# Attention masks moved to VectorE, q spread by transposes, relu into SBUF and the residual added by Pool

**Profiler page.** One profiled execution on the slowest core, in us unless ns is written; L12 is line 12 of the kernel. 1 busy time (PEld: TensorE's weight loads), 2 busy tenths in 40 slices (PEclk: granted clock), 3 DMA queues, 4 the chain that ended last, 5 costly groups with the idle time before them and its releaser, 6 DMA issues. The chain is left out here.

```text
span 2260.7 us, 26551 instructions
## 1 busy us (share of the span) xinstructions
PE 1598.5 (71%) x8464; PEld 1028.0 (45%) x8464; DVE 1474.6 (65%) x2779; ACT 1171.7 (52%) x1733; POOL 1387.8 (61%) x1395
## 2 busy tenths in 40 slices
PE   4767677767677767677767677767677767677753
PEld 3435455445355445455444455444455444455422
DVE  4467766666766667765667766667766667766555
ACT  3445654555654555554455654555654555654433
POOL 2566656766556766656765556766656765656661
PEclk9878888888888889889888889888888888988775
DMA  4256676676676677676676666676676676676565
GB/s 177 76 203 253 227 262 247 230 291 246 223 266 250 223 276 259 228 261 250 224 270 250 238 256 244 239 268 249 239 256 240 247 264 248 246 257 245 200 254 232
DMA packets 150109, 543.40 MB, mean 240 GB/s; under 512 B 18098, under 2 KB 18098, under 8 KB 133588
## 3 DMA queue, kind: packets, MB, share of 16 engines
q1 hardware_dynamic: 90756, 338.27, 40.5%
q0 software_dynamic: 57344, 202.93, 25.3%
q10 hardware_dynamic: 1872, 0.53, 0.2%
HBM read 271.59 MB, written 270.08 MB: 240 GB/s over the span
## 5 line engine op out<-in xcount | busy, mean ns | idle before, releaser
L891 PE MATMUL psC<-yst,mask 128*128 128x512 f32 x1024 | 661.9, 794 | 358.4 <-POOL mask L360 358.4
L874 PE MATMUL psY<-w_sb,h_sb 128*128 128x257 f16 x6144 | 734.1, 279 | 11.6 <-DVE h_sb L603 11.6
L874 PEld LDWEIGHTS psY<-w_sb,h_sb 128*128 128x128 f16 x6144 | 613.2, 100 | 158.9 <-issue 62.7
L891 PEld LDWEIGHTS psC<-yst,mask 128*128 128x128 f32 x1024 | 235.2, 247 | 687.0 <-POOL mask L360 451.0
L489 ACT ACTIVATE yst<-psY 128x514 f32<-128x514 f32 x256 | 151.1, 590 | 560.9 <-PE psY L874 507.9
L358 POOL TENSOR_SCALAR mask<-starts,rkf,yst 128x128 f32<-128x128 f32 x256 | 305.2, 1192 | 170.2 <-DVE junk_d L623 164.8
L369 POOL DMA_INDIRECT ysort<-yst,rank x256 | 324.4, 1267 | 69.7 <-issue 67.7
L348 POOL TENSOR_TENSOR qd<-ident,yst 128x512 f32<-128x512 f32 x64 | 94.9, 1483 | 383.8 <-ACT yst L489 383.8
L380 POOL DMA_INDIRECT gat<-tab,ri x256 | 268.0, 1047 | 95.8 <-issue 69.8
L623 DVE SCALAR_TENSOR_TENSOR junk_d<-qrow,yst,tie 128x1024 int8<-128x1024 f32 x256 | 324.0, 1284 | 0.0
L914 PE MATMUL psT<-ident,gat 128*128 128x128 f32 x1024 | 183.8, 317 | 197.0 <-DVE x_sb L672 166.5
(11 more groups left out here) (81 smaller groups left out, 1134.9 us busy)
## 6 DMA issues: line engine op xcount, KB each, us to landing
tab<-tb SPq DMA_DIRECT2D x128, 1032.0 KB, 3.9
tb<-ysort SPq DMA_DIRECT2D x128, 516.0 KB, 6.2
x_sb<-in_x_dram SPq DMA_DIRECT2D x128, 512.0 KB, 4.5
out_dram<-x_sb SPq DMA_DIRECT2D x128, 512.0 KB, 4.6
ysort<-yst,rank POOLq DMA_INDIRECT x256, 3.8
gat<-tab,ri POOLq DMA_INDIRECT x256, 6.1
gat<-in_adj_dram SPq DMA_DIRECT2D x4, 256.0 KB, 8.3
tab<-row SPq DMA_DIRECT2D x32, 2.0 KB
```

The lines of the kernel that those rows point to most:

```text
L874: step = nc.tensor.matmul(psY[:, t % 2, j, 0:WB], h_sb[:, hp, c, t * P:(t + 1) * P], w_sb[:, wp, c, j * WB:(j + 1) * WB], start=(c == 0 an ...
L891: step = nc.tensor.matmul(psC[:, i, :], mask[:, t % MB, i, :], yst[:, t, 1:O + 1], start=(t == 0), stop=(t == NT - 1))
```

**Old kernel.**

- time, median of 3 runs: 2261.87 us (2261.24 to 2264.44)
- the profiled execution: 2262.95 us, span 2260.7 us
- busy: TensorE, VectorE, ScalarE, Pool: 1598.5, 1474.6, 1171.7, 1387.8 us (71%, 65%, 52%, 61%)
- granted clock of TensorE, mean: 0.844
- q1 and q0, the DMA queues of the loads, stores and indirect transfers: 40.5% and 25.3% of 16 engines' span
- VectorE's residual additions: 256, 682 ns each, 174.6 us in all

**Reference program.**

```python
# x: (32, 512, 1024) f32; adj: (512, 512); wq, wk, bm: (512,)
def reference(x, adj, wq, wk, bm):
    h = jnp.maximum(_layernorm(x, axis=-1), 0.0)
    q = jnp.einsum('c,bcn->bn', wq, h)
    k = jnp.einsum('c,bcn->bn', wk, h)
    scores = q[:, None, :] + k[:, :, None]
    scores = jnp.where(scores > 0, scores, 0.01 * scores)
    att = jax.nn.softmax(scores, axis=-1)
    agg = jnp.einsum('bcn,bmn->bcm', h, att)
    out = jnp.einsum('oc,bcm->bom', adj, agg) + bm[None, :, None]
    return x + jax.nn.relu(out)
```

**Patch.** Where masks, q and the residual are computed.

The masks move from Pool to VectorE, and their buffer holds eight tiles instead of four. Q was spread by matmuls of ones with diagonal matrices that Pool had made; now TensorE transposes a broadcast column of q. Relu writes to a new two-slot SBUF buffer `res` instead of back to PSUM, so the transposes wait for relu and no longer for the addition, and Pool adds the residual instead of VectorE. All orders are new; ScalarE's is cut here.

```diff
--- before.py
+++ after.py
@@ -37,7 +37,7 @@
     P = 128
     CT, OT, NT = C // P, O // P, N // P
     XS = 4
-    MB = 4
...
         mask = sb("mask", [P, MB, 2, P], f32)
         starts = sb("starts", [P, P], f32)
-        qd = sb("qd", [P, 2, NT // 2, P], f32)
         w_sb = sb("w_sb", [P, 2, CT, WC], f16)
         ident = sb("ident", [P, P], f32)
         before = sb("before", [P, P], f32)
         after = sb("after", [P, P], f32)
         ones = sb("ones", [P, P], f32)
+        res = sb("res", [P, 2, 512], f32)
...
-            def q_diagonals(b, h):
-                pool.wait_ge(s_ev, b * NT + 4 * h + 4)
-                if b >= 1:
-                    pool.wait_ge(s_qb, 2 * (b - 1) + h + 1)
-                q = yst[:, 4 * h:4 * h + 4, QC:QC + 1].broadcast_to([P, 4, P])
-                i = ident[:, :].rearrange("p (a n) -> p a n", a=1).broadcast_to([P, 4, P])
-                nc.gpsimd.tensor_tensor(qd[:, h, :, :], i, q, ALU.mult).then_inc(s_qd, 1)
-
-            def masks(b, t):
-                n = b * NT + t
-                pool.wait_ge(s_rk, n + 1)
-                pool.wait_ge(s_u, b + 1)
-                if n == 0:
-                    pool.wait_ge(s_iota, 2)
-                if n >= MB:
-                    pool.wait_ge(s_C, n - MB + 1)
-                nc.gpsimd.tensor_scalar(mask[:, t % MB, 0, :], starts[:, :], rkf[:, t:t + 1], yst[:, t, U1C:U1C + 1],
-                                        ALU.is_gt, ALU.mult)
-                nc.gpsimd.tensor_scalar(mask[:, t % MB, 1, :], starts[:, :], rkf[:, t:t + 1], yst[:, t, U2C:U2C + 1],
-                                        ALU.is_le, ALU.mult).then_inc(s_mask, 1)
...
+            def add(b, g):
+                o, h = divmod(g, 2)
+                pool.wait_ge(s_relu, b * GROUPS + g + 1)
+                xt = x_sb[:, b % XS, o, h * 512:(h + 1) * 512]
+                nc.gpsimd.tensor_tensor(xt, res[:, g % 2, :], xt, ALU.add).then_inc(s_added, 1)
+
             for k in PERIODS:
-                if is_batch(k):
-                    for i in range(0, 2):
-                        masks(k, i)
-                    for i in range(0, 2):
+                if is_batch(k - 2):
+                    for i in range(5, 8):
+                        add(k - 2, i)
+                if is_batch(k - 1):
+                    for i in range(0, 5):
+                        gather(k - 1, i)
+                if is_batch(k):
+                    scatter(k, 0)
+                if is_batch(k - 1):
+                    gather(k - 1, 5)
+                if is_batch(k):
+                    for i in range(1, 3):
                         scatter(k, i)
-                    masks(k, 2)
-                if is_batch(k - 1):
-                    gather(k - 1, 0)
-                if is_batch(k):
-                    masks(k, 3)
-                if is_batch(k - 1):
-                    for i in range(1, 7):
-                        gather(k - 1, i)
-                if is_batch(k):
-                    masks(k, 4)
-                    for i in range(2, 8):
+                if is_batch(k - 1):
+                    gather(k - 1, 6)
+                if is_batch(k):
+                    scatter(k, 3)
+                if is_batch(k - 1):
+                    gather(k - 1, 7)
+                if is_batch(k):
+                    for i in range(4, 8):
                         scatter(k, i)
-                if is_batch(k - 1):
-                    gather(k - 1, 7)
-                if is_batch(k):
-                    for i in range(5, 8):
-                        masks(k, i)
                 if is_batch(k + 2):
                     inverse_root(k + 2)
-                if is_batch(k + 1):
-                    for i in range(0, 2):
-                        q_diagonals(k + 1, i)
+                if is_batch(k - 1):
+                    for i in range(0, 5):
+                        add(k - 1, i)
 
             def relu(b, g):
                 o = g // 2
                 act.wait_ge(s_T, b * GROUPS + g + 1)
-                nc.scalar.activation(psT[:, g % 2, :], psT[:, g % 2, :], ACT.Relu, bias=bias[:, o:o + 1],
+                if b * GROUPS + g >= 2:
+                    act.wait_ge(s_added, b * GROUPS + g - 1)
+                nc.scalar.activation(res[:, g % 2, :], psT[:, g % 2, :], ACT.Relu, bias=bias[:, o:o + 1],
                                      scale=out_scale[:, o:o + 1]).then_inc(s_relu, 1)
...
+                if is_batch(k - 2):
+                    relu(k - 2, 1)
+                if is_batch(k):
+                    y_row(k, 4)
+                if is_batch(k + 1):
+                    normalize(k + 1, 0)
+                if is_batch(k - 1):
+                    sign(k - 1, 6)
+                if is_batch(k - 2):
+                    relu(k - 2, 2)
+                if is_batch(k):
+                    y_row(k, 5)
+                if is_batch(k - 2):
+                    relu(k - 2, 3)
+                if is_batch(k - 1):
+                    sign(k - 1, 7)
+                if is_batch(k):
+                    y_row(k, 6)
+                if is_batch(k - 2):
+                    relu(k - 2, 4)
+                if is_batch(k):
+                    y_row(k, 7)
+                if is_batch(k + 1):
+                    h_hi(k + 1, 0)
+                if is_batch(k):
+                    for t in range(0, 2):
+                        q_row(k, t)
...
             def rank_of(b, t):
                 lo = N - P - P * t
+                if b >= 1:
+                    dve.wait_ge(s_mask, (b - 1) * NT + t + 1)
                 if b * NT + t >= 2:
                     dve.wait_ge(s_rk, b * NT + t - 1)
                 nc.vector.scalar_tensor_tensor(junk_d[:, t % 2, :], qrow[:, :], yst[:, t, QC:QC + 1], tie[:, lo:lo + N],
                                                ALU.subtract, ALU.is_gt, accum_out=rkf[:, t:t + 1]).then_inc(s_rk, 1)
+
+            def masks(b, t):
+                n = b * NT + t
+                dve.wait_ge(s_rk, n + 1)
+                dve.wait_ge(s_u, b + 1)
+                if n == 0:
+                    dve.wait_ge(s_iota, 2)
+                if b >= 1:
+                    dve.wait_ge(s_C, n - MB + 1)
+                nc.vector.tensor_scalar(mask[:, t % MB, 0, :], starts[:, :], rkf[:, t:t + 1], yst[:, t, U1C:U1C + 1],
+                                        ALU.is_gt, ALU.mult)
+                nc.vector.tensor_scalar(mask[:, t % MB, 1, :], starts[:, :], rkf[:, t:t + 1], yst[:, t, U2C:U2C + 1],
+                                        ALU.is_le, ALU.mult).then_inc(s_mask, 1)
...
-            def add(b, g):
-                o, h = divmod(g, 2)
-                dve.wait_ge(s_relu, b * GROUPS + g + 1)
-                xt = x_sb[:, b % XS, o, h * 512:(h + 1) * 512]
-                nc.vector.tensor_tensor(xt, psT[:, g % 2, :], xt, ALU.add).then_inc(s_added, 1)
 
...
             for k in PERIODS:
                 if k == -1:
                     w_lo()
                 if is_batch(k - 1):
                     sum_after(k - 1, 7)
+                if is_batch(k + 1):
+                    h_lo(k + 1, 0)
                 if is_batch(k):
                     q_and_k(k)
+                if is_batch(k - 1):
+                    table_rows(k - 1)
+                if is_batch(k):
                     for i in range(0, 2):
                         rank_of(k, i)
+                    for i in range(0, 2):
+                        masks(k, i)
+                    for i in range(2, 4):
+                        rank_of(k, i)
+                    for i in range(2, 4):
+                        masks(k, i)
                     rank_index(k, 0)
+                    rank_of(k, 4)
+                if is_batch(k + 1):
+                    h_lo(k + 1, 1)
+                if is_batch(k):
+                    masks(k, 4)
+                if is_batch(k + 1):
+                    for i in range(2, 4):
+                        h_lo(k + 1, i)
+                if is_batch(k):
+                    rank_index(k, 1)
+                    rank_of(k, 5)
+                    masks(k, 5)
+                    rank_index(k, 2)
+                if is_batch(k - 1):
+                    denominators(k - 1, 0)
+                if is_batch(k):
+                    for i in range(6, 8):
+                        rank_of(k, i)
                 if is_batch(k + 2):
                     layer_stats(k + 2, 0)
+                if is_batch(k):
                     rank_index(k, 3)
+                    masks(k, 6)
+                if is_batch(k - 1):
+                    for i in range(0, 4):
+                        combined(k - 1, i)
                 if is_batch(k + 2):
                     layer_stats(k + 2, 1)
+                if is_batch(k):
+                    masks(k, 7)
+                if is_batch(k - 1):
                     denominators(k - 1, 1)
                 if is_batch(k + 2):
+                    for i in range(2, 4):
+                        layer_stats(k + 2, i)
+                if is_batch(k - 1):
```

(210 more changed lines are left out.)

59 lines of the change are left out of this document (2 added, 57 removed).

**Estimate beforehand.** The prediction took a loop through all engines, with Pool as a gate, to bound the kernel. Saving 8 us on gathers and 2 us on seeds, 10 us a batch, gave 320 us off 2262: 1940 us, range 1820 to 2090.

**Effect.** New time over old: 0.905, so faster.

The kernel after takes 2048.09 us (median of 4 runs, 2042.23 to 2057.12) against 2263.15 us for the kernel before beside it (4 runs): a ratio of 0.905, 95% interval 0.9012 to 0.9087, or 215 us less. The forecast was 1940 us with a range of 1820 to 2090: the sign and the range held, but the gain is two thirds of the 322 us that the text had put on it.

What follows compares the result with a forecast made beforehand.

Steps and rivals of the forecast that it cites:

- a loop through all engines: From one pair of weight-seed matmuls to the next, a batch takes 68.3 us through all engines; no one busy engine bounds it.
- Pool is a gate: In the loop, Pool issues the first gather 31.5 us after the weight seeds, behind masks and scatters in its order.
- gathers that no longer stand behind masks: In Pool's order, first gathers stand behind three late additions instead of four tiles of masks (9.3 us): 8 us saved.
- the second, at 2 us: In TensorE's queue, seeds follow the ranks directly and the last clear sooner: 2 us of the 11.2 a batch waiting for masks.
- VectorE nearly even: On VectorE, eight additions of 0.68 us leave, 5.5 us, and sixteen masks come, 4 us: nearly even.
- The additions were priced at their time on Pool: On Pool, eight added additions of 128x512 at the diagonals' 1.48 us, 11.9 us.
- The masks were priced at 0.25 us each: On VectorE, sixteen 128x128 masks a batch at an estimated 0.25 us each, 4 us; they take 18.6 us a batch off Pool.
- The way of q: On TensorE, the spread matmuls turn into short transposes of about the same cost; Pool loses the diagonals, 3.0 us a batch.

**Why the direction was right, and the gain a third smaller than forecast.**

The main cause of the gain is that the sixteen masks of a batch left Pool. Moved alone to VectorE (with a buffer of eight tiles), in the old kernel with all else kept, they bring it from 2263 to 2070 us, 194 of the 215 us; with q spread by transposes it is 2050 us, which is the time of the whole change. The rest of the change cancels out: the new orders and relu into SBUF, with the additions kept on VectorE, are worth 110 us more (1940 us), and putting the additions on Pool costs 108 us of it.

That the time fell within the range of 1820 to 2090 us is in part luck: the forecast gave most of its gain to a step that did not shorten the loop, and left out both the cost of the additions and most of what the other parts brought. So it is a coincidence, too, that its 1940 us is the time of the kernel with the additions on VectorE.

Point by point:

- That the kernel is bound by a loop through all engines and that Pool is a gate in it was right: the period went from 68.05 to 61.86 us, and no engine is busy for more than 79% after it.
- The forecast put 8 of 10 us saved on gathers that no longer stand behind masks. The gathers did move by that much (the first one from 32.3 to 23.3 us after the weight seeds), but this was not what shortened the loop. With the masks alone moved, the first gather came only 2.6 us earlier and the period was just as short. The loop closes at its other end: the last scatters, which stood behind masks and late gathers in Pool's order (6.4 us earlier without them; the load of the sorted rows 4.1 us), and the weight seeds, which stood in TensorE's order behind seeds that waited for the last masks (2.2 us sooner after the load). Of these the forecast priced only the second, at 2 us. That size came out, but TensorE's clock, which the forecast did not name, has a part in it: while TensorE stood for these masks the granted clock fell to the lower of its two levels (1.2 GHz), and the last twelve seed matmuls took 7.4 us on average, against 5.3 us at a clock of 1.00 with the masks alone moved.
- The step that failed in the sum is "VectorE nearly even". The additions were priced at their time on Pool, 1.48 us (measured 1.53), and as 5.5 us a batch taken off VectorE; what they do to VectorE while they run was left out. Compared with the same kernel with its additions on VectorE, four groups of VectorE's instructions take 170 us longer beside Pool's additions, 5.3 us a batch: nearly all that the move took off VectorE. The timeline of the kernel after shows it, Pool's additions at L364 among VectorE's running sums:

```profile
1085.77 0.75 DVE L684 SCALAR_TENSOR_TENSOR tb<-tb 128x513 f32<-128x513 f32 x1
1085.84 1.80 POOL L364 TENSOR_TENSOR x_sb<-res,x_sb 128x512 f32<-128x512 f32 x1 [3.33 <-ACT res L479]
1086.43 1.76 DVE L696 SCALAR_TENSOR_TENSOR tb<-tb,nu 128x513 f32<-128x513 f32 x1
...
1088.11 0.74 DVE L684 SCALAR_TENSOR_TENSOR tb<-tb 128x513 f32<-128x513 f32 x1
...
1088.78 0.74 DVE L696 SCALAR_TENSOR_TENSOR tb<-tb,nu 128x513 f32<-128x513 f32 x1
...
1088.96 1.70 POOL L364 TENSOR_TENSOR x_sb<-res,x_sb 128x512 f32<-128x512 f32 x1 [1.32 <-ACT res L479]
1089.44 1.76 DVE L684 SCALAR_TENSOR_TENSOR tb<-tb 128x513 f32<-128x513 f32 x1
```

  Each sum that meets an addition takes 1.76 us instead of 0.75: it was issued in the middle of the addition and ends about half a microsecond after it. These sums stand one after the other and end the loop's way to the next ranks, so the first rank came 3.9 us later than before, 22.1 instead of 18.2 us. With the additions on VectorE it came at 18.7 us: the instructions ahead of it took 6.5 us less, and the additions among them only 3.0 us. The period was 57.90 instead of 61.86 us, and the kernel took 1940 instead of 2048 us. The Trainium skill, "SBUF — State Buffer", section "Who interferes with whom", states that a DVE instruction with two SBUF inputs contends with a GpSimd instruction that reads SBUF; its section "Summary: rules for kernel authors" states that the second one to issue then fully blocks until the first finishes. This trace agrees: the running sums read two tiles of `tb` and stand still beside additions; beside memsets, which read nothing, they keep their 0.75 us.
- The masks were priced at 0.25 us each on VectorE; they take 0.35 us, 5.6 us a batch instead of 4. Even so they were worth moving.
- The way of q was taken as even; put on top of the moved masks, the transposes gave 20 us more. With them Pool's diagonals, 1.1 us each in the kernel with the masks alone moved, no longer stand between the last row of y and q's row.
- Some of the gain went into the DMA: with the last scatter 7.5 us earlier, the load of the sorted rows was issued only 4.0 us earlier, since the scatters took a median of 6.6 us to land instead of 3.8; in both kernels the load is issued 0.15 us after the last of them has landed. Why they land more slowly was not tried; that the same bytes move in a shorter time is an argument, not a proof.

What stays open:

- How the whole cost of Pool's additions divides (108 us by putting them back on VectorE, 102 us by cutting them to one column, the rest of the residual left out). Ahead of the first rank it is VectorE's time alone. With one column and memsets that kept Pool busy for longer than the full additions had, the kernel took 2005 us, 43 us less than the kernel after; so if the memsets cost no less than Pool's own time had, at least 43 us are VectorE's standing still. The remainder holds Pool's own time and effects of the memsets.
- How the 194 us of the masks divide between Pool's order and TensorE's. With the masks on VectorE and memsets at their places in Pool's order the kernel took 2165 us, about half way.
- Whether the new orders or relu into SBUF bring the 110 us; they were not tried apart.

**What to carry to other kernels.**

Work that was moved from VectorE to Pool here was not off VectorE, because it read SBUF and ran beside VectorE's instructions with two SBUF inputs (and some with one, such as the k column): each of them that met an addition took about 1 us longer, against 0.69 us for an addition on VectorE itself. Price such a move on the critical chain of VectorE, look at whether instructions that the diff does not touch became longer, and keep the moved work away from serial chains. When an engine with a fixed order is the gate, follow the whole loop to its closing step before pricing the gain: here the first gather was the visible wait, and the last scatter and the seeds behind late masks were what closed the loop. Try the parts of a combined change apart, since a part worth 110 us can be hidden behind one that costs 108.

**What the runs showed of the hardware that I had not expected.**

- A VectorE instruction on a single column, 0.15 us by itself, takes 1.2 us on average beside Pool's additions, and the 128x8 k column takes 1.13 instead of 0.23 us: about 1 us more, as for a running sum of 128x513 (1.76 instead of 0.75 us), so it is not the size of what waits that sets the wait.
- It goes the other way too. Pool's one-column addition, 0.19 us when VectorE is quiet, took 2.67 us here while running sums followed one another (up to 4.55 us in the whole run), in the timeline of the kernel with one column and memsets:

```profile
1003.65 1.45 POOL L370 MEMSET pad<- 128x720 bf16 x2 [3.22 <-ACT res L486]
...
1005.07 2.67 POOL L371 TENSOR_TENSOR x_sb<-res,x_sb 128x1 f32<-128x1 f32 x1
...
1009.09 0.19 POOL L371 TENSOR_TENSOR x_sb<-res,x_sb 128x1 f32<-128x1 f32 x1
```

- A memset on Pool, which reads nothing from SBUF, leaves the running sums alone and yet stretches VectorE's masks, in the same kernel from 0.34 to 0.83 us, the first of these beside a memset:

```profile
1016.62 0.83 DVE L629 TENSOR_SCALAR mask<-starts,rkf,yst 128x128 f32<-128x128 f32 x1
1016.68 1.47 POOL L370 MEMSET pad<- 128x720 bf16 x2
...
1020.62 0.34 DVE L629 TENSOR_SCALAR mask<-starts,rkf,yst 128x128 f32<-128x128 f32 x1
```
